# A gated layer on eight Trainium2 cores: the early drain of the first four up-projection windows is replaced by three multiplies straight from PSUM

## The chip, the cores and the metric

The kernel runs on the 8 cores of one Trainium2 chip. Each core has its own tokens (1024 of 8192) and reads all the weights; the cores don't exchange anything. The metric is the device time of the slowest core in microseconds (us), as the median of several runs.

## The reference, cut to what matters

```python
xn = layernorm(x)                              # x: (2, 4096, 4096), fp32
s  = silu(xn @ w_gate.T)                       # 4096 -> 11008
# in every row of s the 5504 elements of smallest magnitude are set to 0
s  = s * (xn @ w_up.T)
attn = s @ w_down.T                            # 11008 -> 4096
base = xn @ W_base.T + b_base                  # 4096 -> 4096
moe  = 2.0 * sum_e w[n,e] * (xn @ A[e].T) @ B[e].T   # 8 experts of rank 16
out  = x + attn + base + moe
```

The row-wise selection sits between the gate projection and the product with the up projection: no element of `s * up` can be finished before the threshold of its row is known.

## The kernel before, in words

**Tiles and chunks.** A core treats its 1024 tokens in two chunks (`c` = 0, 1) of 512. A chunk has four token tiles (`m` = 0 to 3) of 128 rows. Weights come in windows of 512 output columns: 22 windows for gate and up (the last is 256 wide), 8 for the base projection, 8 for the down projection. A window of gate, up or base takes 32 k-steps of four matmuls, one for each token tile (128 x 512 output, fp16 operands), so 128 matmuls; its weights come in four transfers of 1 MB (as fp16, converted on the way) into a ring of three slots `wst`, issued by GpSimd.

**The order of a chunk on TensorE.** Layernorm and transposes of x; 22 gate windows (L443), whose outputs ScalarE turns into `S` with silu (L632); the small router products; 8 base windows (L501); 22 up windows (L553); transposes of `S` (L571); 8 down windows (L598).

**The selection** runs on VectorE and ScalarE while TensorE is in the base and up stages. Each token tile in turn is treated so: VectorE finds the largest magnitude of its rows (L874), ScalarE writes the magnitudes to `sab` (L685), and 18 bisection steps follow (`it` = 0 to 17). In a step VectorE counts the elements below `mid` in the left 4608 columns (L886) while ScalarE counts those in the right 6400 (L691); then seven short VectorE instructions (L895 to L911) halve the interval. After the last step VectorE makes the mask and multiplies `S` by it (L916 to L926), which raises the semaphore `vMK`. The four tiles go strictly one after the other. ScalarE also moves the results of the base windows out of PSUM between steps (`drain_ffn`, L668).

**Up windows and PSUM.** The up output of window `wi` and tile `m` is numbered `g = 4*wi + m` and goes to PSUM bank `g % 6`. TensorE may begin group `g` once the bank's former group, `g - 6`, has been read. In every k-step the groups of the four tiles take turns, so a window can't get past its first k-step before all of its four banks are free.

**The early drain.** For the first four windows (`JW = 4`, 16 groups) the kernel doesn't wait for the mask. ScalarE copies the raw up output into one of 8 slots (`USL`) of the buffer `xn16`, which is free by then (`drain_ue`, L676, raises `aUE`), and the bank is free again. Once the mask of its tile is there and the copy has landed, VectorE multiplies `S` by the slot (`emit_ttd`, L862, raises `vUD`), which frees the slot. At which bisection step each copy and each multiply stands in ScalarE's and VectorE's instruction order is computed when the program is built (L53 to L118) from constants for the start of the selection, the length of a tile and of a step, and the pace of TensorE. What comes out of it, as (tile, step), is:

```
copies    (1,17): g0   (2,0): g1 g2 g3   (2,1): g4   (2,2): g5   (2,3): g6   (2,4): g7
          (2,5): g8    (2,6): g9         (2,7): g10  (2,8): g11  (2,9): g12 g13
          (2,10): g14  (2,11): g15
multiplies, as (tile, window)
          (2,0): (0,0) (1,0)   (2,2): (0,1) (1,1)   (2,5): (0,2)   (2,6): (1,2)
          (2,9): (0,3)         (2,10): (1,3)        (3,0): (2,0) (2,1) (2,2) (2,3)
          after tile 3: (3,0) (3,1) (3,2) (3,3)
```

All later groups are multiplied straight from PSUM by VectorE after the selection of all four tiles (L939, raises `vPC`), window by window and tile by tile. The first of these is group 16. Group 22, the third tile of window 5, needs the bank of group 16 and therefore waits for it.

Of the kernel before, what the change touches and what calls it, by code (L numbers as in the profile page):

```python
# [9 lines left out]
OP = mybir.AluOpType  # L10

H = 4096
I = 11008
# [5 lines left out]
NT = 4  # L19
# [3 lines left out]
NW = len(WINS)  # L23
# [23 lines left out]

JW = 4
NUE = JW * NT
USL = 8  # L50
NPTT = (NW - JW) * NT

_SEL0, _PTILE, _PIT = 900.0, 148.0, 7.4  # L53
_PE0, _PG = 1162.0, 6.8


def _sel_pos(t, min_ms):
    for ms in range(min_ms, NT):
        base = _SEL0 + ms * _PTILE
        it = max(0, int(-(-(t - base) // _PIT)))  # L60
        if it <= ITERS - 1:
            return (ms, it)
    return (NT, 0)


def _tt_ready(mw):
    m, w = mw
    return max(_SEL0 + (m + 1) * _PTILE,
               _PE0 + _PG * (4 * w + m + 1) + 8.0)


_TT_ORDER = sorted(((m, w) for m in range(NT) for w in range(JW)),
                   key=_tt_ready)
_TT_POS = {mw: i for i, mw in enumerate(_TT_ORDER)}
_TT_LAST = [max(_TT_POS[(m, w)] for w in range(JW)) for m in range(NT)]

# [1 line left out]
_SLOT, _UE_VUD = {}, {}  # L78
_h = [(-1, s) for s in range(USL)]
_hq.heapify(_h)  # L80
for _g in range(NUE):
    _pf, _s = _hq.heappop(_h)
    _SLOT[_g] = _s
    _UE_VUD[_g] = _pf + 1
    _hq.heappush(_h, (_TT_POS[(_g % NT, _g // NT)], _s))


def _bump(p):
    ms, it = p
    if ms >= NT:  # L90
        return (NT, 0)
    return (ms, it + 1) if it + 1 < ITERS else \
        ((ms + 1, 0) if ms + 1 < NT else (NT, 0))


_ue_pos = {g: _sel_pos(_PE0 + _PG * (g + 1) + 5.0, 1) for g in range(NUE)}
_tt_pos = {mw: _sel_pos(_tt_ready(mw), mw[0] + 1) for mw in _TT_ORDER}
for _ in range(12):
    for g in range(NUE):
        p = _ue_pos[g]  # L100
        if _UE_VUD[g] > 0:
            p = max(p, _bump(_tt_pos[_TT_ORDER[_UE_VUD[g] - 1]]))
        if g > 0:
            p = max(p, _ue_pos[g - 1])
        _ue_pos[g] = p
    prev = None
    for mw in _TT_ORDER:
        p = max(_tt_pos[mw], _ue_pos[4 * mw[1] + mw[0]])
        if prev is not None:
            p = max(p, prev)  # L110
        _tt_pos[mw] = p
        prev = p
_UE_AT = {}
for g in range(NUE):
    _UE_AT.setdefault(_ue_pos[g], []).append(g)
_TT_AT = {}
for mw in _TT_ORDER:
    _TT_AT.setdefault(_tt_pos[mw], []).append(mw)  # L118
# [24 lines left out]
def build_program():  # L143
# [104 lines left out]
    with ExitStack() as ctx:  # L248
# [63 lines left out]
        aUE = sem("aUE"); vUD = sem("vUD")  # L312
# [84 lines left out]
        def _(tensor):  # L397
# [22 lines left out]
            for c in range(CH):  # L420
# [110 lines left out]
                for wi, (w, wl) in enumerate(WINS):  # L531
                    for k0, nk in SUBS_KT:
                        slot = wait_item(gj)
                        for kk in range(nk):
                            k = k0 + kk
                            for m in range(NT):
                                g = wi * NT + m
                                bk = quad[g % 6]
                                if k == 0:
                                    if g >= 6:  # L540
                                        if g - 6 < NUE:
                                            tensor.wait_ge(aUE,
                                                           c * NUE + g - 5)
                                        else:
                                            tensor.wait_ge(
                                                vPC, c * NPTT + g - NUE - 5)
                                    else:
                                        if g < NT:
                                            tensor.wait_ge(aFE,
                                                           n_aFE(c, NWV - 1, g))  # L550
                                        elif c > 0:
                                            tensor.wait_ge(vEP, c * (NWV * NT))
                                mm = mark(tensor.matmul(  # L553
                                    bk[:, 0:wl],
                                    xT[:, k * 512 + m * 128:
                                       k * 512 + (m + 1) * 128],
                                    wst[:, slot * SLOTB + kk * wl:
                                        slot * SLOTB + (kk + 1) * wl],
                                    start=(k == 0), stop=(k == KT - 1)))
                                mm.annotate("mm_up")  # L560
                                if k == KT - 1:
                                    mm.then_inc(pU, 1)
                        gj += 1
                for m in range(NT):
                    tensor.wait_ge(vPC,
                                   c * NPTT + (NW - JW - 1) * NT + m + 1)
                    tensor.wait_ge(vUD, c * NUE + _TT_LAST[m] + 1)
# [7 lines left out]
                for hw in range(NWV):  # L575
                    for k0, nk in SUBS_IT:
                        slot = wait_item(gj)
                        for kk in range(nk):
                            k = k0 + kk
                            for m in range(NT):  # L580
                                g = hw * NT + m
                                bk = quad[g % 6]
                                if k == 0:
# [6 lines left out]
                                    else:  # L590
                                        tensor.wait_ge(
                                            vPC, c * NPTT + NPTT)
# [17 lines left out]
        def _(scalar):  # L610
            napt = [0]

            for c in range(CH):
# [57 lines left out]
                def drain_ue(g):  # L671
                    scalar.wait_ge(pU, c * (NW * NT) + g + 1)
                    if _UE_VUD[g] > 0:
                        scalar.wait_ge(vUD, c * NUE + _UE_VUD[g])
                    s = _SLOT[g]
                    scalar.copy(out=xn16[:, s * 512:(s + 1) * 512],  # L676
                                in_=quad[g % 6][:, 0:512]).then_inc(aUE, 1)

                for m in range(NT):
# [7 lines left out]
                    for it in range(ITERS):  # L687
# [15 lines left out]
                        for g in _UE_AT.get((m, it), []):  # L703
                            drain_ue(g)
                while pend_ffn:
                    drain_ffn()
                for g in _UE_AT.get((NT, 0), []):
                    drain_ue(g)
# [14 lines left out]
        def _(vector):  # L723
# [21 lines left out]
            for c in range(CH):  # L745
                for m in range(NT):
# [33 lines left out]
                    if m == 0 and c > 0:  # L780
                        vector.wait_ge(aUE, c * NUE)
# [74 lines left out]
                def emit_ttd(mt, wt):  # L856
                    g = 4 * wt + mt
                    dw(nD[0])
                    vector.wait_ge(vMK, n_vMK(c, mt))
                    vector.wait_ge(aUE, c * NUE + g + 1)  # L860
                    s = _SLOT[g]
                    dc(vector.tensor_tensor(  # L862
                        out=S[:, mt * I + wt * 512:mt * I + (wt + 1) * 512],
                        in0=S[:, mt * I + wt * 512:mt * I + (wt + 1) * 512],
                        in1=xn16[:, s * 512:(s + 1) * 512], op=OP.mult),
                       vUD)

                for m in range(NT):
# [13 lines left out]
                    for it in range(ITERS):  # L882
# [31 lines left out]
                        for mw in _TT_AT.get((m, it), []):  # L914
                            emit_ttd(*mw)
# [13 lines left out]
                for mw in _TT_AT.get((NT, 0), []):  # L929
                    emit_ttd(*mw)  # L930
                for wi, (w, wl) in enumerate(WINS):
                    if wi < JW:
                        continue
                    for m in range(NT):
                        g = wi * NT + m
                        if wi == JW:
# [61 lines left out]
```

## Time and profile before

| what | us |
|---|---|
| median of 5 runs | 5755.03 (5745.12 to 5768.55) |
| the profiled execution | 5743.93 |
| its span, slowest core (core 3) | 5742.4 |
| spans of the eight cores | 5712.5 to 5742.4 |
| TensorE busy, matmuls | 4433.6 (77% of the span) |
| VectorE busy | 1311.0 (23%) |
| ScalarE busy | 1265.4 (22%) |
| GpSimd busy | 546.8 (10%) |
| granted TensorE clock, mean | 0.877 of full speed |

The shares are means over stages that have different limits: TensorE is nearly always busy in the gate, up and down stages and stands still for long stretches in the second half of the selection, when VectorE and ScalarE are the busy ones. In the profile a line number such as L553 is a line of the kernel; PE is TensorE, DVE is VectorE, ACT is ScalarE, POOL is GpSimd.

### The profile page before, as it was taken

Reading aid. Unit: us, or ns where it says so; the run is one execution under the profiler, and the core shown is the slowest. Engines: PE = TensorE matmul, PEld = TensorE weight load, DVE = VectorE, ACT = ScalarE, POOL = GpSimd, SP = SyncE. Lnnn points to the kernel's source line nnn. Section 1 sums busy time; section 2 is a strip of 40 time slices with the busy share of each in tenths; the row PEclk is TensorE's granted clock in tenths of the full one; section 3 lists DMA queues with packets and bytes.
Section 4 is the critical chain, followed back from the end, with each engine's and each line's share of the span. In section 5 each row is a group of like instructions: output and inputs, shape, how many; then the busy total and the mean of one; then the engine's idle time right before and its main releaser. Section 6 shows DMA issues by size and latency. Waiting matters only on the chain.

```text
span 5742.4 us, 51510 instructions; the slowest of 8 cores (5712.5 to 5742.4 us)
## 1 busy us (share of the span) xinstructions
PE 4433.6 (77%) x20408; PEld 1989.1 (35%) x20408; DVE 1311.0 (23%) x1928; ACT 1265.4 (22%) x1554; POOL 546.8 (10%) x640
## 2 busy tenths in 40 slices
PE   5999957726089978989959999577260899789988
PEld 2444423302034433333424444333020344334433
DVE  2000043577820000000020000435778100000000
ACT  2000043466700031000020000335667000310000
POOL 0111101100011100111101111111000111001110
PEclk9999978858599978999969999788585999689999
DMA  5999957716089947999959999588160899379999
GB/s 116 146 146 145 137 79 121 122 26 101 0 123 150 151 59 105 155 167 159 164 118 146 146 147 139 73 128 124 28 96 0 126 151 149 57 113 155 170 169 151
DMA packets 669371, 683.03 MB, mean 119 GB/s; under 512 B 31184, under 2 KB 651728, under 8 KB 668112
## 3 DMA queue, kind: packets, MB, share of 16 engines
q0 software_dynamic: 631120, 612.61, 75.6%
q1 hardware_dynamic: 38016, 67.13, 3.8%
q8 instruction: 168, 2.75, 0.2%
q14 instruction: 67, 0.55, 0.0%
HBM read 1267.07 MB, written 25.17 MB: 225 GB/s over the span
## 4 chain that ended last, share of the span: by engine, by line
PE 65%; DMA 12%; ACT 10%; DVE 6%; issue 5%; DVEq 0%; ACTq 0%; SPq 0%; POOLq 0%; POOL 0%
PE q L443 21%; PE q L553 19%; PE q L598 15%; PE q L501 8%; ACT sc L691 8%; DMA wst<-wdT 7%; DMA wst<-wbT 3%; PE pt L571 2%; ACT S L718 1%; DVE st L874 1%; DMA ovr<-x 1%; DVE lns L756 1%; ACT S L632 0%; ACT sc L718 0%; DVE S L939 0%
## 5 line engine op out<-in xcount | busy, mean ns | idle before, releaser
L553 PE MATMUL q<-wst,xT 128*128 128x512 f16 (+1 forms) x5632 | 1221.4, 379 | 688.8 <-DVE S L939 416.6
L443 PE MATMUL q<-wst,xT 128*128 128x512 f16 (+1 forms) x5632 | 1220.9, 375 | 24.6 <-ACT S L632 9.4
L598 PE MATMUL q<-wst,S 128*128 128x512 f16 x4128 | 1150.6, 388 | 12.9 <-DVE ovr L958 12.6
L553 PEld LDWEIGHTS q<-wst,xT 128*128 128x128 f16 x5632 | 553.7, 99 | 1356.9 <-issue 747.4
L691 ACT ACTIVATE sc<-ovr,st 128x6400 f16<-128x6400 f16 x144 | 810.7, 5630 | 234.0 <-DVE st L911 194.3
L443 PEld LDWEIGHTS q<-wst,xT 128*128 128x128 f16 x5632 | 548.6, 98 | 696.7 <-issue 86.4
L886 DVE TENSOR_SCALAR_CACHE_REDUCE sc<-ovr,st 128x4608 f16<-128x4608 f16 x144 | 721.7, 5011 | 63.5 <-ACT sc L691 47.9
L598 PE MATMUL q<-wst,sc 128*128 128x512 f16 x1376 | 534.2, 388 | 88.3 <-DMA wst<-wdT 85.8
L598 PEld LDWEIGHTS q<-wst,S 128*128 128x128 f16 x4128 | 410.9, 100 | 522.4 <-issue 60.5
L501 PE MATMUL q<-wst,xT 128*128 128x512 f16 x2048 | 476.6, 398 | 142.4 <-DMA wst<-wbT 142.4
L953 DVE TENSOR_TENSOR ovr<-q,ffst 128x512 f32<-128x512 f32 x64 | 44.1, 689 | 1533.7 <-PE q L598 1328.0
L501 PEld LDWEIGHTS q<-wst,xT 128*128 128x128 f16 x2048 | 208.0, 102 | 410.3 <-issue 190.2
L632 ACT ACTIVATE S<-q 128x512 f16<-128x512 f32 (+1 forms) x176 | 89.2, 592 | 1154.9 <-PE q L443 1154.9
L394 POOL DMA_DIRECT2D wst<-wuT x176 | 153.9, 874 | 1752.5 <-PE q L553 1723.4
L789 DVE COPY g9f<-q 128x9 f32<-128x9 f32 x8 | 0.8, 160 | 1283.9 <-PE q L459 1283.9
L394 POOL DMA_DIRECT2D wst<-wdT x176 | 153.0, 869 | 1440.2 <-PE q L598 1428.8
L939 DVE TENSOR_TENSOR S<-S,q 128x512 f16<-128x512 f16 (+1 forms) x144 | 87.1, 667 | 848.5 <-PE q L553 848.5
L394 POOL DMA_DIRECT2D wst<-wgT x176 | 153.9, 875 | 1280.4 <-PE q L443 1261.0
L718 ACT COPY sc<-pt 128x128 f16<-128x128 f16 x172 | 40.3, 266 | 985.3 <-PE pt L571 985.2
L571 PE MATMUL pt<-eye,S 128*128 128x128 f16 x688 | 159.7, 263 | 107.2 <-ACT S L718 77.4
L598 PEld LDWEIGHTS q<-wst,sc 128*128 128x128 f16 x1376 | 136.9, 99 | 275.1 <-issue 126.7
L617 ACT ACTIVATE lns<-lns 128x1 f32<-128x1 f32 x8 | 1.6, 203 | 732.0 <-DVE lns L761 732.0
(81 smaller groups left out, 1181.4 us busy)
## 6 DMA issues: line engine op xcount, KB each, us to landing
wst<-wgT POOLq DMA_DIRECT2D x168, 1024.0 KB, 10.2
wst<-wuT POOLq DMA_DIRECT2D x168, 1024.0 KB, 9.8
wst<-wdT POOLq DMA_DIRECT2D x160, 1024.0 KB, 12.0
wst<-wbT POOLq DMA_DIRECT2D x64, 1024.0 KB, 10.8
ovr<-x SPq DMA_DIRECT2D x8, 2048.0 KB, 8.7
xs<-x SPq DMA_DIRECT2D x64, 256.0 KB, 10.0
y<-ovr SPq DMA_DIRECT2D x64, 256.0 KB, 7.9
wst<-wdT POOLq DMA_DIRECT2D x16, 768.0 KB, 10.1
```

Source lines behind the costliest of these rows:

```text
L394: gpsimd.dma_start(out=dst, in_=src).then_inc(dW[slot], 16)
L443: mm = mark(tensor.matmul(quad[m][:, 0:wl], xT[:, k * 512 + m * 128: k * 512 + (m + 1) * 128], wst[:, slot * SLOTB + kk * wl: slot * SLOTB ...
L501: mm = mark(tensor.matmul(quad[m][:, 0:512], xT[:, k * 512 + m * 128: k * 512 + (m + 1) * 128], wst[:, slot * SLOTB + kk * 512: slot * SLO ...
L553: mm = mark(tensor.matmul(bk[:, 0:wl], xT[:, k * 512 + m * 128: k * 512 + (m + 1) * 128], wst[:, slot * SLOTB + kk * wl: slot * SLOTB + (k ...
L571: tensor.transpose(pt16[i % NPTB][:, :], S[:, m * I + kt * 128:m * I + (kt + 1) * 128], eye16[:, :]).then_inc(pST, 1)
L598: mm = mark(tensor.matmul(bk[:, 0:512], lhs, wst[:, slot * SLOTB + kk * 512: slot * SLOTB + (kk + 1) * 512], start=(k == 0), stop=(k == IT ...
L632: scalar.activation(out=S[:, m * I + w:m * I + w + wl], in_=quad[m][:, 0:wl], func=AT.Silu).then_inc(aGE, 1)
L691: scalar.activation(out=junkR, in_=sab[:, SEL_L:I], func=AT.Sign, bias=st[:, 3 * m + 2:3 * m + 3], scale=-1.0, accum_out=cl[:, 1:2]).annot ...
L718: scalar.copy(out=dst, in_=pt16[i % NPTB][:, :]).then_inc(aPT, 1)
L756: n = di(vector.bn_stats(lns[:, b0 + 6 * q:b0 + 6 * q + 6], xbuf[:, 512 * q:512 * (q + 1)]))
L886: ins_cnt = vector.tensor_scalar(out=junkL, in0=sab[:, 0:SEL_L], scalar1=mid, scalar2=0.0, op0=OP.is_le, op1=OP.add, accum_out=cl[:, 0:1])
L939: dc(vector.tensor_tensor(out=S[:, m * I + w:m * I + w + wl], in0=S[:, m * I + w:m * I + w + wl], in1=quad[g % 6][:, 0:wl], op=OP.mult), vPC)
```

## The change

The early drain and its planner are taken out. The copies to `xn16` (`drain_ue`), the multiplies from there (`emit_ttd`), the two semaphores and all the waits on them are gone. In their place VectorE multiplies three groups of window 0 straight from PSUM inside the selection, at fixed steps: tile 0 at step (1,16), tile 1 at (2,0), tile 2 at (3,0). Everything else of the up projection, from tile 3 of window 0 on, is multiplied from PSUM after the selection. TensorE's bank wait is now the same for every group from 6 on: group `g` waits for the multiply of group `g - 6`.

```diff
-JW = 4
-NUE = JW * NT
-USL = 8
-NPTT = (NW - JW) * NT
...
@@ tensor, up stage
                                     if g >= 6:
-                                        if g - 6 < NUE:
-                                            tensor.wait_ge(aUE,
-                                                           c * NUE + g - 5)
-                                        else:
-                                            tensor.wait_ge(
-                                                vPC, c * NPTT + g - NUE - 5)
+                                        tensor.wait_ge(vPC,
+                                                       c * (NW * NT) + g - 5)
...
@@ tensor, transposes of S
-                    tensor.wait_ge(vPC,
-                                   c * NPTT + (NW - JW - 1) * NT + m + 1)
-                    tensor.wait_ge(vUD, c * NUE + _TT_LAST[m] + 1)
+                    tensor.wait_ge(vPC, n_vPC(c, NW - 1, m))
...
@@ scalar
-                def drain_ue(g):
-                    scalar.wait_ge(pU, c * (NW * NT) + g + 1)
-                    if _UE_VUD[g] > 0:
-                        scalar.wait_ge(vUD, c * NUE + _UE_VUD[g])
-                    s = _SLOT[g]
-                    scalar.copy(out=xn16[:, s * 512:(s + 1) * 512],
-                                in_=quad[g % 6][:, 0:512]).then_inc(aUE, 1)
...
-                        for g in _UE_AT.get((m, it), []):
-                            drain_ue(g)
...
@@ vector, layernorm
-                    if m == 0 and c > 0:
-                        vector.wait_ge(aUE, c * NUE)
...
@@ vector, selection
-                def emit_ttd(mt, wt):
-                    g = 4 * wt + mt
+                def emit_tt0(mt):
                     dw(nD[0])
                     vector.wait_ge(vMK, n_vMK(c, mt))
-                    vector.wait_ge(aUE, c * NUE + g + 1)
-                    s = _SLOT[g]
+                    vector.wait_ge(pU, n_pU(c, 0, mt))
                     dc(vector.tensor_tensor(
-                        out=S[:, mt * I + wt * 512:mt * I + (wt + 1) * 512],
-                        in0=S[:, mt * I + wt * 512:mt * I + (wt + 1) * 512],
-                        in1=xn16[:, s * 512:(s + 1) * 512], op=OP.mult),
-                       vUD)
-
+                        out=S[:, mt * I:mt * I + 512],
+                        in0=S[:, mt * I:mt * I + 512],
+                        in1=quad[mt % 6][:, 0:512], op=OP.mult), vPC)
+
+                _TT0_AT = {(1, 16): 0, (2, 0): 1, (3, 0): 2}
...
-                        for mw in _TT_AT.get((m, it), []):
-                            emit_ttd(*mw)
+                        if (m, it) in _TT0_AT:
+                            emit_tt0(_TT0_AT[(m, it)])
...
-                for mw in _TT_AT.get((NT, 0), []):
-                    emit_ttd(*mw)
                 for wi, (w, wl) in enumerate(WINS):
-                    if wi < JW:
-                        continue
                     for m in range(NT):
+                        if wi == 0 and m < 3:
+                            continue
                         g = wi * NT + m
-                        if wi == JW:
+                        if wi == 0:
                             vector.wait_ge(vMK, n_vMK(c, m))
                         vector.wait_ge(pU, n_pU(c, wi, m))
```

## Rows read from the trace of the kernel before

**Rows 1.** The page's chain that ended last, its shares by line.

```profile
PE q L443 21%; PE q L553 19%; PE q L598 15%; PE q L501 8%; ACT sc L691 8%; DMA wst<-wdT 7%; DMA wst<-wbT 3%; PE pt L571 2%; ACT S L718 1%; DVE st L874 1%; DMA ovr<-x 1%; DVE lns L756 1%; ACT S L632 0%; ACT sc L718 0%; DVE S L939 0%
```

**Rows 2.** Stages: length, busy (count) PE, PEld, DVE, ACT, POOL; clock, DMA.

```profile
97.00:703.00 606.00, 595.40 (x2688) 261.69 (x2686) 0.00 (x0) 42.64 (x82) 72.56 (x83) 1.00 0.99 143
...
1394.00:1598.00 204.00, 0.00 (x0) 0.00 (x0) 167.45 (x227) 135.24 (x45) 0.74 (x1) 0.50 0.04 6
...
1629.00:2064.00 435.00, 430.99 (x2046) 198.96 (x2045) 38.92 (x65) 0.00 (x0) 55.94 (x64) 1.00 1.04 148
...
2197.00:2870.00 673.00, 618.61 (x2737) 270.75 (x2737) 38.11 (x56) 1.69 (x3) 76.34 (x88) 0.96 1.06 160
```

**Rows 3.** Timeline of PE, up stage of chunk 0: start, length, instructions, idle before.

```profile
1117.71 30.64 PE L553 MATMUL q<-wst,xT 128*128 128x512 f16 x130 [9.20 <-DMA wst<-wuT]
1235.10 0.59 PE L553 MATMUL q<-wst,xT 128*128 128x512 f16 x1 [86.74 <-ACT xn L676]
1263.84 30.53 PE L553 MATMUL q<-wst,xT 128*128 128x512 f16 x128 [28.16 <-ACT xn L676]
...
1335.20 58.33 PE L553 MATMUL q<-wst,xT 128*128 128x512 f16 x255 [5.68 <-ACT xn L676]
1598.08 30.99 PE L553 MATMUL q<-wst,xT 128*128 128x512 f16 x129 [204.54 <-DVE S L939]
1629.29 27.81 PE L553 MATMUL q<-wst,xT 128*128 128x512 f16 x128 [0.22 <-DVE S L939]
...
2049.74 14.10 PE L553 MATMUL q<-wst,xT 128*128 128x256 f16 x125 [0.33 <-DVE S L939]
```

**Rows 4.** The same of chunk 1: the restart, and the last piece.

```profile
4465.60 30.83 PE L553 MATMUL q<-wst,xT 128*128 128x512 f16 x129 [204.74 <-DVE S L939]
...
4924.31 7.15 PE L553 MATMUL q<-wst,xT 128*128 128x256 f16 x64 [0.40 <-DMA wst<-wuT]
```

**Rows 5.** Timeline of ACT, selection of tiles 1 to 3, chunk 0.

```profile
1124.60 5.63 ACT L691 ACTIVATE sc<-ovr,st 128x6400 f16<-128x6400 f16 x1 [1.72 <-DVE st L911]
...
1228.76 5.63 ACT L691 ACTIVATE sc<-ovr,st 128x6400 f16<-128x6400 f16 x1 [1.72 <-DVE st L911]
...
1257.51 5.63 ACT L691 ACTIVATE sc<-ovr,st 128x6400 f16<-128x6400 f16 x1 [2.74 <-DVE st L880]
...
1270.02 5.63 ACT L691 ACTIVATE sc<-ovr,st 128x6400 f16<-128x6400 f16 x1 [5.34 <-DVE st L911]
...
1293.17 0.59 ACT L676 CAST xn<-q 128x512 f16<-128x512 f32 x1 [17.43 <-PE q L553]
...
1417.99 5.63 ACT L691 ACTIVATE sc<-ovr,st 128x6400 f16<-128x6400 f16 x1 [1.72 <-DVE st L911]
...
1446.74 5.63 ACT L691 ACTIVATE sc<-ovr,st 128x6400 f16<-128x6400 f16 x1 [2.74 <-DVE st L880]
...
1579.20 5.63 ACT L691 ACTIVATE sc<-ovr,st 128x6400 f16<-128x6400 f16 x1 [1.72 <-DVE st L911]
```

**Rows 6.** Timeline of ACT, first and last step of tile 2, chunk 1.

```profile
4125.70 5.63 ACT L691 ACTIVATE sc<-ovr,st 128x6400 f16<-128x6400 f16 x1 [2.74 <-DVE st L880]
...
4285.33 5.63 ACT L691 ACTIVATE sc<-ovr,st 128x6400 f16<-128x6400 f16 x1 [1.72 <-DVE st L911]
```

**Rows 7.** Timeline of DVE: within a step, and after the last mask, chunk 0.

```profile
1234.65 0.16 DVE L895 SCALAR_TENSOR_TENSOR cu<-cl 128x1 f32<-128x1 f32 x1 [0.84 <-ACT sc L691]
...
1595.91 1.43 DVE L862 TENSOR_TENSOR S<-S,xn 128x512 f16<-128x512 f16 x4 [0.17 <-DVE S L926]
1597.26 2.47 DVE L939 TENSOR_TENSOR S<-S,q 128x512 f16<-128x512 f16 x4
```

**Rows 8.** Instructions of L862, L939 and L676: duration min/median/max in ns.

```profile
L862 DVE TENSOR_TENSOR S<-S,xn x32: 416/424/426, 1270.0 to 4464.4; 128x512 f16<-128x512 f16 x32
...
L939 DVE TENSOR_TENSOR S<-S,q x144: 414/680/690, 1597.3 to 4932.2; 128x512 f16<-128x512 f16 x136, 128x256 f16<-128x256 f16 x8
...
L676 ACT CAST xn<-q x32: 562/574/596, 1234.4 to 4246.1; 128x512 f16<-128x512 f32 x32
```

More of the change, by code:

```diff
@@ L46 @@
 SUBS_IT = _subs(IT)
-JW = 4
-NUE = JW * NT
-USL = 8
-NPTT = (NW - JW) * NT
[L53 to L75, printed above, removed]
-import heapq as _hq
[L78 to L100, printed above, removed]
-        if _UE_VUD[g] > 0:
[L102 to L118, printed above, removed]
 ITEMS = []
@@ L311, in build_program @@
         aPT = sem("aPT"); aGE = sem("aGE"); aCR = sem("aCR")
-        aUE = sem("aUE"); vUD = sem("vUD")
         aEXP = sem("aEXP"); aHWT = sem("aHWT"); aFE = sem("aFE")
@@ L591, in _ @@
                                         tensor.wait_ge(
-                                            vPC, c * NPTT + NPTT)
+                                            vPC, c * (NW * NT) + NW * NT)
                                 if m == 0:
@@ L669, in drain_ffn @@
                                 in_=quad[m][:, 0:512]).then_inc(aFE, 1)
-                def drain_ue(g):
-                    scalar.wait_ge(pU, c * (NW * NT) + g + 1)
-                    if _UE_VUD[g] > 0:
-                        scalar.wait_ge(vUD, c * NUE + _UE_VUD[g])
-                    s = _SLOT[g]
-                    scalar.copy(out=xn16[:, s * 512:(s + 1) * 512],
-                                in_=quad[g % 6][:, 0:512]).then_inc(aUE, 1)
                 for m in range(NT):
@@ L702, in _ @@
                                 drain_ffn()
-                        for g in _UE_AT.get((m, it), []):
-                            drain_ue(g)
                 while pend_ffn:
                     drain_ffn()
-                for g in _UE_AT.get((NT, 0), []):
-                    drain_ue(g)
                 for m in range(NT):
```

## The prediction, made before the changed kernel ran

> **What bounds the kernel now.** I read the page's chain first. It is mostly TensorE: gate, up, down and base matmuls carry 63% of the span, and the only large share that is neither TensorE nor a weight transfer is ScalarE's counting, L691, with 8% [rows 1]. So there is one place in each chunk where the selection holds TensorE up, and the change works exactly there. Next the stages as windows: what is to be seen is that between 1394 and 1598 us TensorE runs nothing, while VectorE and ScalarE are busy, and that from 1629 to 2064 it is busy without a break at a granted clock of 1.00 [rows 2]. The down stage is TensorE with late weights: its 2752 matmuls at the up stage's pace of 0.219 us each (28.03 for 128) would take 603 us, and it lasts 673.
>
> Third, TensorE's timeline in the up stage. There the reader should see five windows being run ahead of the end of the selection: 130 matmuls at 1117.71 (window 0 and the two free banks of window 1), one at 1235.10, the rest of window 1 from 1263.84, window 2 after it (a row left out there), and windows 3 and 4 in the 255 matmuls from 1335.20. Then it stands still for 204.54 us until a multiply of L939 and restarts at 1598.08 [rows 3]. From the restart to the end of the stage (2049.74 + 14.10) it needs 465.8 us. Chunk 1 has the same picture: a wait of 204.74 us, restart at 4465.60, end at 4931.46, 465.9 us [rows 4].
>
> So the time of this place is: (end of the selection) + (windows still to run) x (28.03 us, from one start to the next: 27.81 + 0.22). An early window is worth 28.03 us exactly because TensorE would otherwise idle; a microsecond taken off the selection is worth one too. The change trades the one for the other.
>
> **What is lost: three early windows.** I follow the bank rule through the new order. Groups 0 to 5 need no new wait, as before: window 0 and the first k-step of half of window 1. Group 6 needs the multiply of group 0, now at step (1,16); group 7 that of group 1, at (2,0). So window 1 runs early in tile 2, with little difference to now (it restarts at 1263.84 now; after step (2,0) it is about 1271). Group 8 needs the multiply of group 2 at (3,0), so it can put out one matmul. Group 9 needs that of group 3, and this stands behind the last mask. So TensorE has two windows done when the selection ends, not five: windows 2, 3 and 4 move behind it. Cost: 3 x 28.03 = 84.1 us, plus one matmul (0.2) since one instead of two of the stalled window is done in advance: 84.3 us per chunk. The pace is the one that 15 successive windows show at clock 1.00: (2049.74 - 1629.29) / 15 = 28.03 [rows 2, 3]. The bound above it is the gate stage, 606 us for 2688 matmuls or 28.86 a window [rows 2]: 3 x 0.83 = 2.5 us more per chunk. Below it nothing speaks. The slower start after the long idle time (30.99 + 0.22 for the first window) is there once before and once after.
>
> **What is gained: a shorter selection.** A step with nothing beside it takes (1228.76 - 1124.60) / 14 = 7.44 us, and the first gap of a tile is 1270.02 - 1257.51 = 12.51 us, because VectorE then counts only after ScalarE has. From the first to the eighteenth ScalarE count of an undisturbed tile that is 12.51 + 16 x 7.44 = 131.6 us. Tile 2, with 15 of the 16 copies and 8 multiplies, takes 1417.99 - 1257.51 = 160.5 us [rows 5], so 28.9 us are the early drain's. These are hardly the copies themselves (0.574 us each, [rows 8]) but waits in ScalarE's order for TensorE: one copy alone waited 17.43 us for its window [rows 5], and the next count stood behind it, and VectorE's behind that. Tile 3, with four multiplies after its first step, takes 1579.20 - 1446.74 = 132.5, 0.9 too long. In chunk 1 tile 2 takes 4285.33 - 4125.70 = 159.6 [rows 6], 28.1 too long; for tile 3 I take 0.9 again.
>
> After the last mask four multiplies from the buffer go ahead of the first one from PSUM now: from 1595.91 to TensorE's restart at 1598.08 are 2.17 us. In the new order the very first multiply frees the bank: 0.68 and the 0.14 that TensorE takes to follow, so 0.8: 1.4 us gained [rows 3, 7].
>
> **What is added.** Three multiplies from PSUM inside the selection, 0.68 us each [rows 8]. VectorE waits 0.84 us for ScalarE at the end of every step [rows 7], which covers the one at (1,16) wholly. After a first step the cover is smaller, since VectorE's next count begins a little later than ScalarE's. Nothing to 0.68 for each is the bound; near the cover I take 0.1, so 0.2 per chunk. If there were no cover it would be 2.0 per chunk. Nothing else waits there: behind each stands VectorE's own next count, and the group's matmuls have been over for long (window 0 ends at 1148, step (1,16) is at about 1228). After the restart, the banks of window 2 come free at VectorE's pace of about 0.6 us (four in 2.47 us, [rows 7]) and TensorE is one bank further behind: 0.2 more. The taken wait of the layernorm on `aUE` is for copies that are long done: nothing. The four multiplies of window 1 behind the selection lie under TensorE's window 2, which lasts 31 us.
>
> Of the multiplies alone a row says this: from the buffer 0.424 and, with the copy, 0.998 us; from PSUM 0.680 [rows 8]. The Trainium skill ("VectorE: DVE Perf Modes", Rules for kernel authors) says of elementwise work on a matmul's output: take the slower operation straight from PSUM, or copy to SBUF first if many operations follow. Here one follows, so by this rule the new form is the right one; the trace agrees as far as the engines' work goes. It says nothing of what a bank held until then costs TensorE, and that is the larger number here; what the rule alone would give is the second rival.
>
> **The sum.** Chunk 0: 84.3 - 28.9 - 0.9 - 1.4 + 0.4 = +53.5. Chunk 1: 84.3 - 28.1 - 0.9 - 1.4 + 0.4 = +54.3. The later stages start that much later and do the same work. Together +108 us. On the profiled execution, 5743.9 us, that is 5852. This execution is 11 us under the median of the runs, 5755.0; against the median the same sum gives **5863 us**, which is what I predict, +1.9%.
>
> **Rivals.**
>
> First, the early drain lay wholly beside other work, and its removal gives nothing back: only the windows are lost, +84.3 x 2 = 169, 5924 us. For it speaks that the copies and buffer multiplies are short. Against it stands tile 2's length beside tile 3's in the same chunk, 28 us more with the same 18 steps [rows 5].
>
> Second, on the other side: what counts is the work and the waits on ScalarE and VectorE, and TensorE catches up. Then 32 x (0.998 - 0.680) = 10 us of work fall away, with the waits some 60 us in both chunks, and the time is 5695. It decides if a window behind the selection costs less than 30.8 / 3 = 10.3 us. The row says 28.03, with TensorE busy all through, so hardly anything speaks for this. The same in other words: without further windows lost, tiles 2 and 3 would have to give back 84 us, 54 more than the disturbance measured, which is 1.6 us on each of some 34 steps; of a step's 7.44 us ScalarE's count alone takes 5.63 and the short VectorE instructions follow it.
>
> Third, even window 1 isn't early any more, since a new multiply stalls or comes too late: 28.0 more per chunk, 5919. Against it: window 0 is done some 80 us before step (1,16), and tile 2 and 3 leave 300 us for window 1.
>
> Fourth, the down stage gives something back or takes more. Its 70 us of late weights depend on how eight cores share the memory, and the cores' offsets to each other can change. Half of it back in both chunks would be 5793; I know of no reason for either direction.
>
> **Chances and range.** The forecast 0.87, the first rival 0.05, the second 0.02, the third 0.02, the fourth 0.04. About 0.3% (17 us) is what a measurement of this kernel can tell from no change. All cases but the second are slower by more than that: slower 0.97, within 0.3% 0.01, faster 0.02. The range of the forecast: the median of five runs can lie 10 to 13 us to either side by the spread shown; the gate's pace would add 5, uncovered multiplies 4, and an unchanged down stage is an assumption on 2 x 70 us of waits, for which I allow a tenth, 14, either way. Not all of it falls together: 5841 to 5887.
>
> **What the changed kernel's profile would show.** TensorE's up stage: 130 matmuls, one at about 1230, 126 or so from about 1271, one at about 1425, then nothing until about 1567, a stall of some 265 us between windows 1 and 2 against 204 now, ended by L939's successor. From the restart to the end about 550 us against 466. In tile 2, 131.6 us from the first to the eighteenth ScalarE count, and no idle time of ScalarE that TensorE ends in tiles 2 and 3. Windows after the restart every 28.03 us. Gate, base, transposes and down stages as long as now. The prediction is wrong if tile 2 keeps more than a few of its 29 us, if windows after the restart run at another pace, or if the down stage's waits change by tens of microseconds.

## The result, and the profile after

The changed kernel takes 5868.6 us (median of 6 runs; before 5755.6, 10 runs). The ratio is 1.0197, interval 1.0180 to 1.0215: 2% slower. 5863 was predicted. Now and then the cores of a die show a lower granted clock in a whole execution, and such runs (one of the six, two of the ten) are in these two medians (without them 5865.9 and 5754.3) but in no ratio and no time below. The other runs of the changed kernel lie between 5846 and 5877 us.

TensorE's timeline of the changed kernel, up stage of chunk 0, on its slowest core (start, length, instructions, idle before and what ended it). L476 is the former L553, L767 the multiply inside the selection, L842 the one behind it:

```profile
1135.94 30.42 PE L476 MATMUL q<-wst,xT 128*128 128x512 f16 x130 [11.75 <-DMA wst<-wuT]
1247.84 0.58 PE L476 MATMUL q<-wst,xT 128*128 128x512 f16 x1 [81.48 <-DVE S L767]
1289.46 29.38 PE L476 MATMUL q<-wst,xT 128*128 128x512 f16 x125 [41.04 <-DVE S L767]
1450.00 0.58 PE L476 MATMUL q<-wst,xT 128*128 128x512 f16 x1 [131.17 <-DVE S L767]
1586.50 30.61 PE L476 MATMUL q<-wst,xT 128*128 128x512 f16 x130 [135.91 <-DVE S L842]
1617.33 27.81 PE L476 MATMUL q<-wst,xT 128*128 128x512 f16 x128 [0.22 <-DVE S L842]
...
2133.43 3.65 PE L476 MATMUL q<-wst,xT 128*128 128x256 f16 x32 [0.25 <-DMA wst<-wuT]
```

Against [rows 3]: two windows run before the long stand, not five (where 255 matmuls stood at 1335 there is nothing, but for one lone matmul). The bank that opened at (3,0) let just that one through, 314.1 us after the stage's start; the prediction's 1425 would be 307, and about 312 with the 12.5 us that a tile's first step takes. The stand of 204.54 us has become 131.17 and 135.91. This core began the stage 18 us later than the core of [rows 3], so times are to be read from the stage's start: the restart comes 450.6 us after it, 480.4 before.

The stages of the same core (columns as in [rows 2]): the granted clock is 0.51 and 0.50 in the two halves of the gap, in which TensorE runs next to nothing, and 1.00 in the windows after the restart (1.00 is the upper of its two levels, 2.4 GHz; 0.50 the lower, 1.2 GHz).

```profile
1320.00:1450.00 130.00, 0.00 (x0) 0.03 (x1) 104.70 (x136) 88.52 (x30) 0.00 (x0) 0.51 0.00 1
1451.00:1586.00 135.00, 0.00 (x0) 0.00 (x0) 111.01 (x158) 95.43 (x34) 0.88 (x1) 0.50 0.05 8
1618.00:2124.00 506.00, 501.85 (x2322) 225.44 (x2321) 45.03 (x73) 0.00 (x0) 63.19 (x73) 1.00 1.05 148
```

ScalarE's timeline, first and last counts of tiles 2 and 3 (L604 is the former L691), to be set against [rows 5]:

```profile
1275.76 5.63 ACT L604 ACTIVATE sc<-ovr,st 128x6400 f16<-128x6400 f16 x1 [2.75 <-DVE st L785]
...
1407.91 5.63 ACT L604 ACTIVATE sc<-ovr,st 128x6400 f16<-128x6400 f16 x1 [1.92 <-DVE st L816]
...
1436.67 5.63 ACT L604 ACTIVATE sc<-ovr,st 128x6400 f16<-128x6400 f16 x1 [2.75 <-DVE st L785]
...
1568.96 5.63 ACT L604 ACTIVATE sc<-ovr,st 128x6400 f16<-128x6400 f16 x1 [1.72 <-DVE st L816]
```

Tile 2 now takes 132.2 us from its first to its last count (160.5 before) and tile 3 132.3 (132.5 before). ScalarE waits for TensorE nowhere in this stretch.

VectorE's timeline: the multiply at (1,16) and the short instruction at the end of the step behind it, the multiply at (2,0), and the first ones behind the last mask.

```profile
1247.01 0.69 DVE L767 TENSOR_TENSOR S<-S,q 128x512 f16<-128x512 f16 x1
...
1252.90 0.16 DVE L800 SCALAR_TENSOR_TENSOR cu<-cl 128x1 f32<-128x1 f32 x1 [0.28 <-ACT sc L604]
...
1288.62 0.69 DVE L767 TENSOR_TENSOR S<-S,q 128x512 f16<-128x512 f16 x1 [0.44 <-issue]
...
1585.67 3.08 DVE L842 TENSOR_TENSOR S<-S,q 128x512 f16<-128x512 f16 x5 [0.17 <-DVE S L831]
```

After the multiply at (1,16) VectorE still waits 0.28 us for ScalarE where [rows 7] show 0.84: 0.56 us of the cover are used up, none of it seen in the step's length. Behind the last mask, TensorE goes on 0.83 us after VectorE's first instruction at 1585.67; before it took 2.17.

For all cores of the profiled execution, means over the eight in us, read from TensorE's timelines of each:

| part of the span | before | after | |
|---|---|---|---|
| start to the up stage, chunk 0 | 1109.3 | 1114.3 | +5.0 |
| up stage, start to restart | 479.7 | 450.6 | -29.1 |
| up stage, restart to end | 466.0 | 549.7 | +83.7 |
| transposes of S, down, all up to the next up stage | 1913.0 | 1911.5 | -1.5 |
| up stage of chunk 1, start to restart | 479.8 | 449.9 | -29.9 |
| up stage of chunk 1, restart to end | 466.1 | 549.8 | +83.7 |
| to the end | 814.5 | 812.3 | -2.2 |
| mean span | 5728.3 | 5838.0 | +109.7 |

The change is +108.4 us in the two up stages, and +1.3 in all the rest.

### The profile page after: what moved, and what is told of

Read it like the earlier page. It is cut to its first block, busy times and chain, and to the rows that moved or that the text cites. A ratio compares the mean times of both kernels' runs of the same rounds, so it can differ in the third digit from the quotient of the medians.

```text
span 5864.3 us, 51363 instructions; the slowest of 8 cores (5814.3 to 5864.3 us)
## 1 busy us (share of the span) xinstructions
PE 4434.2 (76%) x20408; PEld 1990.4 (34%) x20408; DVE 1320.4 (23%) x1928; ACT 1246.5 (21%) x1522; POOL 548.1 (9%) x640
## 4 chain that ended last, share of the span: by engine, by line
PE 64%; ACT 12%; DMA 11%; DVE 6%; issue 5%; DVEq 0%; ACTq 0%; SPq 0%; POOLq 0%; POOL 0%
PE q L370 20%; PE q L476 18%; PE q L519 16%; ACT sc L604 10%; PE q L428 8%; DMA wst<-wdT 7%; DMA wst<-wbT 3%; PE pt L492 2%; ACT S L627 1%; DVE st L779 1%; DMA ovr<-x 1%; DVE lns L665 1%; ACT S L553 0%; DVE S L842 0%; ACT sc L627 0%
## 5 line engine op out<-in xcount | busy, mean ns | idle before, releaser
L476 PE MATMUL q<-wst,xT 128*128 128x512 f16 (+1 forms) x5632 | 1211.5, 377 | 810.2 <-DVE S L767 506.9
L476 PEld LDWEIGHTS q<-wst,xT 128*128 128x128 f16 x5632 | 550.3, 98 | 1471.8 <-issue 855.9
L604 ACT ACTIVATE sc<-ovr,st 128x6400 f16<-128x6400 f16 x144 | 810.7, 5630 | 253.5 <-DVE st L816 213.7
L428 PE MATMUL q<-wst,xT 128*128 128x512 f16 x2048 | 493.9, 408 | 149.1 <-DMA wst<-wbT 138.2
L553 ACT ACTIVATE S<-q 128x512 f16<-128x512 f32 (+1 forms) x176 | 89.3, 592 | 1153.2 <-PE q L370 1153.2
L842 DVE TENSOR_TENSOR S<-S,q 128x512 f16<-128x512 f16 (+1 forms) x170 | 103.3, 670 | 1001.7 <-PE q L476 1001.4
L353 PE MATMUL pt<-eye,xn 128*128 128x128 f16 x256 | 56.4, 265 | 134.5 <-DVE xn L690 94.7
```

Source lines behind the costliest of these rows:

```text
L428: mm = mark(tensor.matmul(quad[m][:, 0:512], xT[:, k * 512 + m * 128: k * 512 + (m + 1) * 128], wst[:, slot * SLOTB + kk * 512: slot * SLO ...
L476: mm = mark(tensor.matmul(bk[:, 0:wl], xT[:, k * 512 + m * 128: k * 512 + (m + 1) * 128], wst[:, slot * SLOTB + kk * wl: slot * SLOTB + (k ...
L553: scalar.activation(out=S[:, m * I + w:m * I + w + wl], in_=quad[m][:, 0:wl], func=AT.Silu).then_inc(aGE, 1)
L604: scalar.activation(out=junkR, in_=sab[:, SEL_L:I], func=AT.Sign, bias=st[:, 3 * m + 2:3 * m + 3], scale=-1.0, accum_out=cl[:, 1:2]).annot ...
L842: dc(vector.tensor_tensor(out=S[:, m * I + w:m * I + w + wl], in0=S[:, m * I + w:m * I + w + wl], in1=quad[g % 6][:, 0:wl], op=OP.mult), vPC)
```

## The experiments

Seven kernels, one of them timed twice. "Start to restart" and "restart to end" are means of the eight cores for chunk 0 and chunk 1, read as in the table above. Ratios are to the kernel before, run beside them on the same chip.

### One window less in advance

```diff
-                _TT0_AT = {(1, 16): 0, (2, 0): 1, (3, 0): 2}
+                _TT0_AT = {}
...
-                        if wi == 0 and m < 3:
+                        if wi < 0:
                             continue
```

> The changed kernel without its three multiplies inside the selection: all 88 are made after the last mask, so TensorE has only window 0 done when the selection ends, not windows 0 and 1. Theory (a window that is run ahead is worth its whole length, 28.0 us, since TensorE idles otherwise): the selection hardly changes (start of the up stage to the restart 450 us, as in the changed kernel), the stretch from restart to end grows from 549.6 to about 577.7; +28 us per chunk, +56 in all, about 5925 us. Rival (TensorE catches up elsewhere, a window is worth less): the time stays near that of the changed kernel, 5869.

Measured: 5907.0 us, ratio 1.0277 (1.0250 to 1.0304). Start to restart 450.0 and 451.3, restart to end 577.3 and 577.2, so the up stages last 27.0 and 28.9 us longer than those of the changed kernel. Its timeline has one stand of 417 us:

```profile
1122.36 32.43 PE L476 MATMUL q<-wst,xT 128*128 128x512 f16 x130 [9.80 <-DMA wst<-wuT]
1572.26 29.95 PE L476 MATMUL q<-wst,xT 128*128 128x512 f16 x129 [417.47 <-DVE S L842]
```

The stages come out as the theory has them. The total is 18 us under the forecast: in the changed kernel's profile the slowest core had entered the up stage 22 us after the mean of the eight, here 9, and the slowest core is what is timed; another 4 us are the stages outside the two up stages. On the mean span the difference is 51.7 us, in the two up stages 56. The three multiplies of the new order are thus worth 52 to 56 us, and without them the selection is not shorter by more than 0.6 us. The rival is out.

### Two windows drained instead of four

```diff
-JW = 4
+JW = 2
```

> The kernel before with the early drain for two windows instead of four (8 copies, 8 multiplies from the buffer; the copies stand at the same steps as before). Theory (waits of ScalarE for TensorE are what the early drain costs the selection): of the three such waits of before (17.4, 6.7 and 7.6 us) only the first stays, so start to restart falls from 480 to about 468, and three windows are done early instead of five, so restart to end grows from 466 to 522: +44 per chunk, about 5845 us. Rival 1 (the copies and multiplies themselves cost, in proportion to their number): half of 29 us comes back, start to restart 465, about 5840; the timeline of ScalarE tells the two apart, not the total. Rival 2 (the drain costs nothing): start to restart stays at 480, about 5868.

Measured: 5839.5 us, ratio 1.0152 (1.0132 to 1.0172). Start to restart 466.1 and 465.6, restart to end 521.6 and 521.8. The total lies where both the theory and its first rival put it, so ScalarE's timeline decides:

```profile
1298.13 0.59 ACT L676 CAST xn<-q 128x512 f16<-128x512 f32 x1 [16.55 <-PE q L553]
1298.62 5.63 ACT L691 ACTIVATE sc<-ovr,st 128x6400 f16<-128x6400 f16 x1
...
1304.24 0.57 ACT L676 CAST xn<-q 128x512 f16<-128x512 f32 x1
1306.06 5.63 ACT L691 ACTIVATE sc<-ovr,st 128x6400 f16<-128x6400 f16 x1 [1.25 <-DVE st L911]
1311.69 0.56 ACT L676 CAST xn<-q 128x512 f16<-128x512 f32 x1
1313.50 5.63 ACT L691 ACTIVATE sc<-ovr,st 128x6400 f16<-128x6400 f16 x1 [1.25 <-DVE st L911]
```

The reader is to see one copy that waits 16.55 us for TensorE, with the next count close behind it, and then copies that finish between the counts and leave the step at 7.44 us (1306.06 to 1313.50). The 15.5 us over the changed kernel's 450.6 are this one wait: its step lasts 22.8 us, 15.3 more than the 7.44 (15.5 more in chunk 1), though only one of the eight copies stands in it. The rival that the drain costs nothing is out too.

### The work without the waits

```diff
+                        for g in _UE_AT.get((m, it), []):
+                            ...
+                            scalar.copy(out=xn16[:, ...], in_=h16[:, 0:512]
+                                        ).then_inc(aDM, 1)
...
+                        for mw in _TT_AT.get((m, it), []):
+                            dw(nD[0])
+                            di(vector.tensor_tensor(
+                                out=xn16[:, 0:512], in0=h16[:, 0:512],
+                                in1=h16[:, 0:512], op=OP.mult))
```

> The changed kernel with idle work added: 16 copies of 512 columns on ScalarE and 16 multiplies of 512 columns on VectorE, at the bisection steps where the kernel before has its own, from a buffer to a buffer, so that they wait for nothing of TensorE; their results are not used. Theory (the 29 us in tile 2 are waits, not work): start to restart grows from 450 by 1 to 4 us, of which 1.4 lie behind the last mask; about 5873 us. Rival (the work itself lengthens the selection): it grows by 29 us per chunk, about 5927 us.

Measured: 5864.7 us, ratio 1.0200 (1.0178 to 1.0221), the changed kernel's own 1.0197. Start to restart 454.8 and 453.5: the 32 added instructions cost 4.2 and 3.6 us per chunk, of the 29. The added copies take 0.60 us each (0.574 in the kernel before, where they read PSUM), the added multiplies 0.42 as there. So the work is not quite free, 13% of what the early drain cost the selection, and the rest was waiting. Where it lengthens the selection is also seen: on the mean of the cores tile 2 takes 132.8 us in both chunks (132.1 and 131.9 in the changed kernel), tile 3 134.0 and 133.3 (132.3 and 132.1), and from the last count to the restart are 19.2 us (17.5).

### The same copies at later-proof steps

The 16 groups of before are copied and multiplied at steps chosen so that TensorE is through with them; the planner is replaced by two tables.

```diff
+COPY_AT = {(1, 6): [0, 1], (1, 7): [2, 3], (1, 11): [4, 5], (1, 12): [6, 7],
+           (1, 16): [8, 9], (2, 1): [10, 11, 12], (2, 2): [13],
+           (2, 4): [14, 15]}
+MUL_AT = {(1, 8): [0], (1, 13): [4], (1, 17): [8], (2, 0): [1, 5],
+          (2, 1): [9], (2, 2): [12], (2, 3): [13],
+          (3, 0): [2], (3, 1): [6], (3, 2): [10], (3, 3): [14]}
```

> The kernel before with the same 16 copies and 16 multiplies from the buffer, but placed at steps at which the matmuls they need are over: the first copies at (1,6) instead of (1,17). Five windows are run early, as before. Theory (only the waits of ScalarE for TensorE cost the selection, and they come from copies placed one window too early): start to restart about 453 us instead of 480, restart to end 466 as before: -27 per chunk, about 5702 us. Rival (the work lengthens tile 2 wherever it stands): about 5755 us, as before.

Measured: 5693.9 us, ratio 0.9899 (0.9882 to 0.9916). Start to restart 453.1 and 453.2, restart to end 465.6, so the up stages are 27.0 and 27.1 us shorter than before; the mean span is 52.9 us shorter. Once the base results are moved out ScalarE waits for TensorE nowhere in the selection, and TensorE runs its five windows earlier:

```profile
1119.19 33.25 PE L530 MATMUL q<-wst,xT 128*128 128x512 f16 x130 [9.23 <-DMA wst<-wuT]
1154.81 29.43 PE L530 MATMUL q<-wst,xT 128*128 128x512 f16 x128 [2.36 <-ACT xn L651]
1192.02 29.59 PE L530 MATMUL q<-wst,xT 128*128 128x512 f16 x128 [7.79 <-ACT xn L651]
...
1286.93 29.68 PE L530 MATMUL q<-wst,xT 128*128 128x512 f16 x127 [5.88 <-ACT xn L651]
1572.34 30.86 PE L530 MATMUL q<-wst,xT 128*128 128x512 f16 x129 [255.73 <-DVE S L840]
```

The restart at 1572.34 is 453.2 us after the stage's start, and the long stand is longer than before (255.73 against 204.54 us) in a faster kernel: it is the windows ahead of it that count, not the length of the stand. The planner's constants had been off: it has the first up group at 1162 and tile 2 at 1196, where the trace of before shows the up stage from 1117.71 and tile 2's counts from 1257.51 [rows 3, 5]. So copies that could stand in tile 1 were put at its end and into tile 2. There the first copy of each of windows 1, 2 and 3 (g4, g8, g12) stood in ScalarE's order before its window was over, and ScalarE waited 17.43, 6.68 and 7.64 us, because the copies that free that window's banks had themselves come only a few steps before; no other copy waited for TensorE.

### Ten windows in advance

Both ways together: from PSUM where the mask is there, into a slot where it isn't, and multiplies also before a tile's first count (step -1).

```diff
+COPY_AT = {(1, 6): [1], (1, 7): [2, 3], (1, 11): [5], (1, 12): [6, 7],
+           (1, 16): [9], (1, 17): [10], (2, 0): [11], (2, 1): [14, 15],
+           (3, 0): [19, 23], (3, 5): [27], (3, 10): [31]}
+MUL_AT = {(1, 6): [0], (1, 11): [4], (1, 16): [8],
+          (2, -1): [1, 5, 9, 12, 13], (2, 5): [16, 17], (2, 10): [20],
+          (2, 11): [21], (3, -1): [2, 6, 10, 14, 18, 22],
+          (3, 4): [24, 25], (3, 5): [26], (3, 9): [28, 29], (3, 10): [30],
+          (3, 14): [32, 33], (3, 15): [34]}
```

> Both ways of emptying a bank together: VectorE multiplies a group straight from PSUM where the mask of its tile is there already, ScalarE copies it to one of the 8 slots only where it isn't (12 copies), each at a step at which its matmuls are over; some multiplies stand before the first count of a tile, where VectorE waits 6 us anyway. By the bank rule ten windows are done when the selection ends. Theory (each window run ahead is worth 28.03 us, work beside the counts costs nearly nothing): the up stage lasts 453 + (466 - 5 x 28) = 779 us from its start to its end, against 946 before and 1000 after the change, in both chunks; about 5420 us. Rival (TensorE's early windows take as long as the steps allow, and a copy or multiply that comes too early holds the selection by up to a step, 7.4 us): each miss adds up to 8 us per chunk; a loss of 20 to 60 us in all, 5440 to 5480. Second rival (the multiplies from PSUM lengthen the steps by 0.7 us each): 21 of them, +15 per chunk, 5450.

Measured: 5407.4 us, ratio 0.9394 (0.9367 to 0.9420). The up stages last 777.5 us each, 779 were expected. Neither rival is seen. TensorE still stands for 83.54 us once, between windows 5 and 6.

### Twelve windows in advance

```diff
-                sync.wait_ge(vMK, c * NT + NT)
+                sync.wait_ge(vUD, c * NCP + NCP)
...
+COPY_AT = {(1, 6): [1], (1, 7): [2, 3], (1, 11): [5], (1, 12): [6, 7],
+           (1, 16): [9], (1, 17): [10, 11], (2, 1): [14, 15],
+           (2, 5): [18, 19], (2, 10): [22, 23], (3, 0): [27, 31],
+           (3, 5): [35], (3, 10): [39], (3, 15): [43]}
+MUL_AT = {(1, 6): [0], (1, 11): [4], (1, 16): [8],
+          (2, -1): [1, 5, 9, 12, 13], (2, 4): [16, 17], (2, 9): [20, 21],
+          (2, 14): [24, 25], (3, -1): [2, 6, 26, 28, 29, 10, 14, 18, 22],
+          (3, 1): [30], (3, 4): [32, 33], (3, 5): [34], (3, 9): [36, 37],
+          (3, 10): [38], (3, 14): [40, 41], (3, 15): [42]}
```

> As the ten-window kernel, with four more slots in the buffer xs, whose first transfer of the down stage waits for the last multiply from the buffer instead of for the last mask. 17 copies. Twelve windows are done when the selection ends, which is all that TensorE can do from the up stage's start to there. Theory: 453 + (466 - 7 x 28) = 723 us from start to end of the up stage, about 5310 us. Rival (TensorE has no slack left, so every late window comes on top, and the later transfer to xs delays the first results of the down stage): 5330 to 5380.

The two runs of it that count gave 5303 and 5300 us, too few for an interval, so it was timed again:

> The twelve-window kernel once more, with more rounds, for an interval: about 5302 us, 0.921 of the kernel before.

Again only two count, 5311 and 5326 us (before beside them: nine, median 5761): ratio 0.9232, interval 0.9197 to 0.9267. The up stages last 720.7 and 721.4 us in the first timing's profile and 721.3 and 721.8 in the second's, against 723 expected. TensorE's timeline (second timing):

```profile
1119.73 30.21 PE L533 MATMUL q<-wst,xT 128*128 128x512 f16 x130 [9.83 <-DMA wst<-wuT]
1157.21 29.81 PE L533 MATMUL q<-wst,xT 128*128 128x512 f16 x128 [7.28 <-DVE S L843]
1194.78 29.80 PE L533 MATMUL q<-wst,xT 128*128 128x512 f16 x128 [7.76 <-DVE S L843]
...
1541.36 30.66 PE L533 MATMUL q<-wst,xT 128*128 128x512 f16 x128 [7.12 <-DVE S L843]
1573.13 0.38 PE L533 MATMUL q<-wst,xT 128*128 128x512 f16 x1 [1.10 <-DVE S L843]
1573.73 28.07 PE L533 MATMUL q<-wst,xT 128*128 128x512 f16 x128 [0.22 <-DVE S L843]
```

Most windows start some 37.5 us after the one before, about five steps of 7.44: 30 us of matmuls and a wait for the step that empties the banks. At 1573 the selection is over and TensorE goes on without a stand. The expectation's "all that TensorE can do" is not shown: of the 454 us up to there it waits some 95 for banks, so it is the steps at which they come free that allow twelve. The rival's extra is not seen. From the end of the second up stage to the end of the span are 813.4 us on the mean of the cores in the first timing's profile, 812.3 in the changed kernel; the 820.9 of the second timing are then not the later transfers to `xs`, which both have. Its chip shows such a lengthening in another kernel too (816.8 in the sixteen-step kernel below).

### A shorter selection

```diff
-ITERS = 18
+ITERS = 16
...
-                _TT0_AT = {(1, 16): 0, (2, 0): 1, (3, 0): 2}
+                _TT0_AT = {(1, 14): 0, (2, 0): 1, (3, 0): 2}
```

> The changed kernel with 16 bisection steps for a token tile instead of 18 (the threshold is found less finely; the multiply of tile 0 moves from step 16 to 14 of tile 1). Theory (from the up stage's start to the restart only the selection counts, microsecond for microsecond): tiles 1, 2 and 3 are 2 x 7.44 us shorter each, so start to restart falls from 450 to 406, restart to end stays at 549.7; -45 per chunk, about 5780 us. Rival (TensorE or the weights hold the stage as well, so that a shorter selection is only partly worth its time): more than 5800 us.

Measured: 5751.5 us, ratio 0.9965 (0.9924 to 1.0006), so no different from the kernel before. That is 114 us less than the changed kernel (115 on the mean span), where 89 were expected. Start to restart 391.0 and 389.9, restart to end 549.9 and 549.2. The fall is 59.6 and 60.0 us, not 45: 8 steps of 7.44 are 59.5. My expectation had taken tile 0's two steps for hidden behind the base stage. ScalarE's timeline shows why they aren't. The base results are moved out two per step, so the number of steps done when the base stage ends is fixed; with 16 steps in tile 0 the last of these moves (L589) falls two steps further into tile 1, behind its fourth count:

```profile
1111.46 5.64 ACT L604 ACTIVATE sc<-ovr,st 128x6400 f16<-128x6400 f16 x1
...
1119.84 0.59 ACT L589 CAST ffst<-q 128x512 f16<-128x512 f32 x1 [0.60 <-DMA ffn_scr<-ffst]
1120.33 5.63 ACT L604 ACTIVATE sc<-ovr,st 128x6400 f16<-128x6400 f16 x1
1127.77 5.63 ACT L604 ACTIVATE sc<-ovr,st 128x6400 f16<-128x6400 f16 x1 [1.72 <-DVE st L816]
```

The theory holds all the same, and more strictly than I had put it: a step less in each of the four tiles, tile 0 included, is worth its 7.44 us.

## Why the prediction was right, point by point

**Three windows lost, 84.3 us per chunk.** Restart to end grew by 83.7 in both chunks, and the windows run every 28.03 us. The step held, and the first experiment shows the price of a single window (27.6 and 27.4 us more from restart to end) from the other side.

**A shorter selection, 28.9 and 28.1 us in tile 2.** Start to restart fell by 29.1 and 29.9 us; the sum of all terms was -30.8 and -30.0. On the mean of the cores tile 2 fell from 159.7 to 132.1 us in chunk 0 and from 159.6 to 131.9 in chunk 1, so by 27.6 and 27.7: the forecast had set it against an ideal 131.6, and in chunk 0 on a core whose tile 2 was 0.8 us longer than the mean. Tile 3 gave back 0.2 and 0.4 us, not 0.9. That tile 2's excess is waits was only argued in the prediction, from one of them. The trace of before has two more in that tile, beside the 17.43 us of [rows 5]:

```profile
1328.38 0.59 ACT L676 CAST xn<-q 128x512 f16<-128x512 f32 x1 [6.68 <-PE q L553]
...
1364.75 1.07 ACT L676 CAST xn<-q 128x512 f16<-128x512 f32 x2 [7.64 <-PE q L553]
```

The three steps in which these waits stand last 23.6, 12.9 and 14.3 us, together 28.5 more than three of 7.44. The runs with work but no waits (4 us in all, 0.7 to 1.0 of it in tile 2) and with the copies moved (27 us back) confirm it. So "hardly the copies themselves" is right for tile 2; most of the 4 us of work lies in tile 3 and behind the last mask, where the prediction had priced it apart (0.9 and 1.4).

**What was added, 0.4 us.** Tiles 2 and 3 of chunk 0 take 0.6 and 0.7 us more than the undisturbed 131.6, where 0.1 each was set, but the multiplies explain little of it. The first experiment has none inside the selection, and its tiles 2 and 3 take 132.0 us in chunk 0 and 132.3 in chunk 1: most tiles of these kernels have a step or two, usually eight apart, that are up to 0.4 us longer, and the traces don't say why. In the changed kernel the step behind the multiply at (2,0) lasts 7.62 us and the one behind (3,0) 7.44, so 0.2 and nothing is the most that these two cost; the one at (1,16) is wholly hidden, as stated. The same longer steps are in the 0.9 that the prediction read off tile 3 of before: only 0.6 (0.7 in chunk 1) stand at the four multiplies, and the rest did not come back. This, with tile 2, is why the restart came 1.7 us later than summed in chunk 0.

**Behind the last mask, 1.4 us gained.** 2.17 us became 0.83: 1.34.

**Later stages unchanged.** +1.3 us on the mean of the cores over all other stages. The mean span rose by 109.7, the slowest core's by 121.9 us (5742.4 to 5864.3): it enters the up stage 22 us after the mean of the cores, that of before 8 us. The medians rose by 113, 5 more than forecast. The prediction has no term for the cores' lag, so that its total came this close is in part chance. The close sum for the two up stages (+108.4 against +107.8) is a little lucky too, since the windows cost 1.2 us less and the selection gave back 1.8 less than summed.

**The rivals.** The first (nothing given back) is refuted by 29 us in each chunk, the third by window 1 at 1289.46. The fourth left no mark beyond 2 us in the stages from the transposes on. Of the second, the rule of the Trainium skill ("VectorE: DVE Perf Modes", Rules for kernel authors: straight from PSUM, or a copy first if many operations follow) the runs show its use and its limit. For the engines' work it holds: the multiply from PSUM takes 0.69 us against 1.00 for copy and multiply. The rule names no time; the time that the second rival made of the work alone, 5695, missed the measurement by 174 us, since the copy's worth was the bank that it freed. The ten- and twelve-window kernels follow the rule wherever the mask is there and copy only where it isn't.

## What to carry to other kernels

While one engine stands still for another's result, price an operation on the waiting side by what it lets that engine do ahead, here 84 us for three windows against some 4 us of copies and multiplies, and not by its own length. A copy placed in another engine's instruction order must come after its data are there: find the steps from the trace and not from constants, since one early copy held the next count back by 17 us, more than two bisection steps. Count each window or step in the span from a common event (here the up stage's start) before comparing two profiles, because the slowest core need not be the same one.

## What the runs showed that I had not expected

The eight cores enter the up stage at times that lie in groups some 16 us apart (1101 and 1117 us before; 1136 on one core after). In all ten profiles it is the two cores of a pair (0 and 1, 2 and 3, and so on) that are 13 to 16 us apart; why, no run shows. Most of the lag stays with the core to the end, though not all: from there to the end of the span the cores of before take 4612 to 4633 us. Since the slowest core is timed, this moved totals by 10 us beside stages that agreed within 1. Short copies beside the counts are nearly free on ScalarE: three in a row take 1.54 us together and leave the next count where it was. And a stand of TensorE is no measure of loss: the stand of 255.73 us belongs to a kernel 1% faster than the one with 204.54.
